# New cost estimates and one bank less for waiting scores in a list scheduler that fixes every engine's order

## The diff under test

It alters the numbers of `WORK`, by which the simulation orders the steps, in 25 of its entries, and sets `HELD` from 6 to 5. No instruction's shape, data or count is touched; what can differ is the order of the steps on each engine, the bank that each uses, and which of DVE and ACT copies a transposed tile of the wide attentions (the entry `"any"`).

```diff
--- before.py
+++ after.py
@@ -45,27 +45,27 @@
 PARTS.update({("hT", phase): 2 for phase in (0, 6, 1, 2, 5, 3, 4, 10)})
 
 WORK = {
-    ("scores", "x"): [("PE", .616), ("DVE", .792)], ("scores", "self"): [("PE", .8), ("DVE", .56)],
-    ("scores", "cross"): [("PE", .85), ("DVE", .56)], "again": [("PE", .32), ("ACT", .45)],
-    ("flipped", "self"): [("PE", 1.15), ("ACT", .42)], ("flipped", "cross"): [("PE", .9), ("ACT", .5)],
+    ("scores", "x"): [("PE", .88), ("DVE", .72)], ("scores", "self"): [("PE", .88), ("DVE", .56)],
+    ("scores", "cross"): [("PE", .85), ("DVE", .56)], "again": [("PE", .288), ("ACT", .45)],
+    ("flipped", "self"): [("PE", .92), ("ACT", .42)], ("flipped", "cross"): [("PE", .9), ("ACT", .5)],
     ("probs", "x"): [("ACT", 1)], ("divide", "x"): [("DVE", .75)], ("probsT", "x"): [("PE", .48), ("any", .55)],
-    ("values", "x"): [("PE", 1.85), ("DVE", .7)], ("values", "self"): [("PE", 1.56), ("DVE", 3)],
-    ("values", "cross"): [("PE", 1.75), ("DVE", 2.2)], "ctxT": [("PE", .25), ("ACT", .4)], "masks": [("DVE", 1.76)],
+    ("values", "x"): [("PE", 1.85), ("DVE", .7)], ("values", "self"): [("PE", 1.3), ("DVE", 3)],
+    ("values", "cross"): [("PE", 1.75), ("DVE", 2.2)], "ctxT": [("PE", .175), ("ACT", .4)], "masks": [("DVE", 1.6)],
     "pos": [("DVE", 2.5)], "rot": [("PE", .7), ("DVE", .3)], "begin": [("POOL", 9)],
-    "stats": [("DVE", 1.04), ("POOL", .72)], "norm": [("DVE", .38)], "kproj": [("PE", .9), ("ACT", .48)],
-    "vproj": [("PE", .665), ("ACT", .6)], "qproj": [("PE", 1.76), ("ACT", .6)],
+    "stats": [("DVE", .88), ("POOL", .72)], "norm": [("DVE", .38)], "kproj": [("PE", .9), ("ACT", .6)],
+    "vproj": [("PE", .95), ("ACT", .6)], "qproj": [("PE", 1.76), ("ACT", .6)],
     "ff1": [("PE", 1.76), ("ACT", .65, "gelu")], "qk": [("PE", 3.75)], "rotary": [("DVE", 2.4)],
-    "zero": [("POOL", 1.2)], "zeroq": [("POOL", 1.4)], "halves": [("POOL", .8)], "v": [("PE", 1.76), ("ACT", .7)],
-    "stackT": [("PE", .48), ("ACT", .6)], "ckv": [("PE", .9)], "ksplit": [("DVE", 2)], "cq": [("PE", .81)],
-    "qsplit": [("DVE", .6)], "memw": [("PE", .36), ("ACT", .4)], "gmem": [("PE", .9), ("ACT", .4)],
-    "mq": [("PE", .9), ("ACT", .42)], "mdivide": [("DVE", .9)], "mctx": [("PE", .9)],
+    "zero": [("POOL", 1.2)], "zeroq": [("POOL", 1.4)], "halves": [("POOL", 1)], "v": [("PE", 1.76), ("ACT", .7)],
+    "stackT": [("PE", .624), ("ACT", .6)], "ckv": [("PE", .9)], "ksplit": [("DVE", 2.4)], "cq": [("PE", .9)],
+    "qsplit": [("DVE", .78)], "memw": [("PE", .3), ("ACT", .4)], "gmem": [("PE", .9), ("ACT", .4)],
+    "mq": [("PE", .9), ("ACT", .42)], "mdivide": [("DVE", .9)], "mctx": [("PE", .63)],
     "mscores": [("PE", .99), ("DVE", .75), ("ACT", 1.05)], "mprobsT": [("PE", .48), ("ACT", .6)],
-    "mvalues": [("PE", .9), ("ACT", .42)], "mgate": [("PE", 1.3), ("DVE", .75), ("ACT", .6, "sigmoid")],
+    "mvalues": [("PE", .9), ("ACT", .42)], "mgate": [("PE", 1.69), ("DVE", .75), ("ACT", .66, "sigmoid")],
     "fuse": [("DVE", 2.9), ("POOL", .75)], "fused": [("DVE", .45)],
-    "gateup": [("PE", 3.5), ("ACT", .336, "silu"), ("DVE", 1.2)], "down": [("PE", 2.4), ("DVE", .43)],
-    "ff2": [("PE", 1.584), ("DVE", .43)], "out": [("PE", 1.76), ("DVE", .516)],
-    ("out", 2): [("PE", .36), ("DVE", .43)], "gateup tail": [("PE", 1.8), ("ACT", .42, "silu"), ("DVE", 1.2)],
-    ("hT", 1): [("PE", .275), ("DVE", 1.9)], ("hT", 5): [("PE", .25), ("DVE", 1.9)],
+    "gateup": [("PE", 2.8), ("ACT", .42, "silu"), ("DVE", 1.2)], "down": [("PE", 2.4), ("DVE", .43)],
+    "ff2": [("PE", 1.76), ("DVE", .43)], "out": [("PE", 1.76), ("DVE", .387)],
+    ("out", 2): [("PE", .45), ("DVE", .301)], "gateup tail": [("PE", 1.8), ("ACT", .42, "silu"), ("DVE", .96)],
+    ("hT", 1): [("PE", .25), ("DVE", 1.9)], ("hT", 5): [("PE", .25), ("DVE", 1.71)],
     ("hT", 3): [("PE", .25), ("ACT", .65)], "hT": [("PE", .25), ("ACT", 1.1)],
 }
 
@@ -306,7 +306,7 @@
 TURNS = [at for b in range(0, B, SLOTS) for at in ((0, b), (0, b + 1), (1, b), (1, b + 1), (2, b), (2, b + 1), (4, b), (4, b + 1))]
 
 
-SLACK, HELD = 0.1, 6
+SLACK, HELD = 0.1, 5
 
 CHAINS = {"hT", "mscores", "mprobsT", "mvalues", "mgate", "mctx", "mq", "cq", "stackT", "again", "out"}
```

## The computation

```python
# layers 0 and 3 (16 heads of 64)
q, k, v = split_heads(layernorm(x) @ Wq * scale), *split_heads(media @ Wkv)
attn = softmax(where(media_mask, q @ k.T, neg_inf))
x = x + tanh(attn_gate) * (attn @ v) @ Wo
x = x + tanh(ff_gate) * gelu(layernorm(x) @ W1) @ W2
# layer 1 (16 heads of 16, then 16 heads of 8)
mixed = where(vm, rms(x) @ v_qkv, rms(x) @ l_qkv)        # rotary on q and k
x = x + where(vm, ctx @ v_dense, ctx @ l_dense)          # ctx: causal softmax(q k) v
x = x + cross(rms(x) @ cq_w, encoder @ ckv_w) @ cdense_w
x = x + where(vm, v_mlp(rms(x)), l_mlp(rms(x)))          # silu(gate) * up, 688 wide
# layer 2
m = memory @ W_mem
c = softmax(x @ m.T / 16) @ m
x = rmsnorm(x + sigmoid([x, c] @ W_gate + b_gate) * c)
```

## The kernel as it stood

| | before |
|---|---|
| median of 3 runs | 901.77 us |
| profiled execution, its own time | 901.77 us |
| span of its trace | 899.6 us |
| PE busy | 862.4 us (96%) |
| PE weight loads busy | 651.4 us (72%) |
| DVE busy | 520.7 us (58%) |
| ACT busy | 423.0 us (47%) |
| POOL busy | 64.9 us (7%) |
| mean granted clock of PE | 0.991 |
| instructions | 16748 |

### Its profile

One profiled execution on the slowest core, in us unless ns is written; L12 is line 12 of the kernel. 1 busy time (PEld: TensorE's weight loads), 2 busy tenths in 40 slices (PEclk: granted clock), 3 DMA queues, 4 the chain that ended last, 5 costly groups with the idle time before them and its releaser, 6 DMA issues.

```text
span 899.6 us, 16748 instructions
## 1 busy us (share of the span) xinstructions
PE 862.4 (96%) x6150; PEld 651.4 (72%) x6150; DVE 520.7 (58%) x1926; ACT 423.0 (47%) x1076; POOL 64.9 (7%) x105
## 2 busy tenths in 40 slices
PE   6999999889899999999999999999998999999998
PEld 4778767556567888777877777776665778877777
DVE  2865654656655156886328776366557333488851
ACT  3866525232442427766138583332343415378631
POOL 2210110100000000000000101000000000000000
PEclk9999999999999999999999999999989999999999
DMA  8500210500000003011230001132000000200000
GB/s 272 186 2 1 94 47 1 190 2 1 3 1 2 0 7 100 1 52 51 78 117 1 1 23 73 47 122 69 2 2 1 1 1 1 94 1 1 1 1 23
DMA packets 23247, 37.68 MB, mean 42 GB/s; under 512 B 2400, under 2 KB 17328, under 8 KB 23168
## 3 DMA queue, kind: packets, MB, share of 16 engines
q1 hardware_dynamic: 20656, 29.97, 10.0%
q0 software_dynamic: 912, 3.51, 1.1%
q10 hardware_dynamic: 1600, 3.15, 1.0%
HBM read 35.57 MB, written 1.05 MB: 41 GB/s over the span
## 4 chain that ended last, share of the span: by engine, by line
PE 87%; DVE 6%; ACT 3%; issue 2%; DMA 1%; POOL 0%; SPq 0%; ACTq 0%; DVEq 0%
PE bank L1057 32%; PE bank L1070 17%; PE bank L962 9%; PE bank L1034 7%; PE bank L1007 6%; PE bank L1046 6%; PE bank L986 3%; PE bank L1079 3%; PE bank L1119 1%; DVE unread L1573 1%; ACT probs L1358 1%; DVE qc_tmp L1551 1%; PE bank L996 1%; DMA x<-x 1%; PE bank L1158 1%
## 5 line engine op out<-in xcount | busy, mean ns | idle before, releaser
L1358 ACT ACTIVATE probs<-masked,negmax 128x256 f32<-128x256 f32 x256 | 127.1, 500 | 46.7 <-DVE negmax L1573 28.0
L1573 DVE CUSTOM_DVE_ANT_0 masked<-bank,media 128x256 f32<-128x256 f32 x256 | 96.5, 420 | 57.7 <-ACT probs L1358 28.8
L1591 DVE TENSOR_SCALAR probs<-probs,rsum 128x256 f32<-128x256 f32 x256 | 79.2, 352 | 4.6
L1418 POOL TENSOR_TENSOR rstd<-ms,half 128x1 f32<-128x1 f32 (+1 forms) x60 | 35.1, 584 | 625.9 <-DVE ms L1480 423.1
L1376 ACT ACTIVATE probsT<-bank 128x512 f32<-128x512 f32 (+1 forms) x128 | 60.2, 556 | 30.7 <-PE bank L996 16.1
L1057 PE MATMUL bank<-hT,w_gu 128*128 128x256 f32 x320 | 72.8, 382 | 1.4 <-DVE hT L1545 1.4
L1007 PE MATMUL bank<-ident,probs 128*128 128x128 f32 x512 | 70.5, 276 | 1.1 <-ACT kT L1265 1.0
L1007 PEld LDWEIGHTS bank<-ident,probs 128*128 128x128 f32 x512 | 57.8, 140 | 18.7 <-issue 14.2
L1057 PEld LDWEIGHTS bank<-hT,w_gu 128*128 128x128 f32 x320 | 59.8, 190 | 13.0 <-issue 3.3
L962 PE MATMUL bank<-kT,qT 64*128 64x256 f32 x512 | 66.6, 393 | 0.0
L1265 ACT ACTIVATE probsT<-bank 128x512 f32<-128x512 f32 x89 | 49.0, 592 | 27.4 <-PE bank L1007 27.4
(11 more groups left out here) (173 smaller groups left out, 1368.8 us busy)
## 6 DMA issues: line engine op xcount, KB each, us to landing
w<-L_W SPq DMA_DIRECT2D x8, 1024.0 KB, 6.6
w_kv<-L_Wkv SPq DMA_DIRECT2D x6, 512.0 KB, 4.5
w_q<-L_Wq SPq DMA_DIRECT2D x3, 1024.0 KB, 7.5
w_o<-L_Wo SPq DMA_DIRECT2D x3, 1024.0 KB, 5.6
w_gu<-L_v_gate SPq DMA_DIRECT2D x2, 688.0 KB, 4.2
w_gu<-L_l_gate SPq DMA_DIRECT2D x2, 688.0 KB, 5.5
w_gu<-L_v_up SPq DMA_DIRECT2D x2, 688.0 KB, 7.3
w_gu<-L_l_up SPq DMA_DIRECT2D x2, 688.0 KB, 8.6
```

The source lines that it names most:

```text
L1358: last = nc.scalar.activation(probs[:, m % PROBS, t, :], masked[:, m % MASKED, t, :], ACT.Exp, bias=negmax[:, m % SMALL, t:t + 1], scale=-1.0,
L1418: nc.gpsimd.tensor_tensor(rstd[:, s, rows], ms[:, s, rows], half[:, rows], ALU.pow).then_inc(rstd_ready, 1)
L1573: last = nc.vector.tensor_tensor_reduce(out=less, in0=bank_of(step)[:, t * T:t * T + cols], in1=mask, scale=1.0, scalar=BIG, op0=ALU.add, ...
L1591: last = ts(p_t, p_t, rsum[:, m % SMALL, t:t + 1], None, ALU.mult)
```

## Timing with the edit

The edit cost 0.58% of the run time.

| | before | after |
|---|---|---|
| median | 901.71 us (7 runs, 899.63 to 903.34) | 906.44 us (7 runs, 904.47 to 910.28) |
| ratio, 95% interval | | 1.0058 (1.0039 to 1.0078) |
| profiled execution, its own time | 901.77 us | 906.99 us |
| span of its trace | 899.6 us | 905.0 us |
| PE busy | 862.4 us | 864.5 us |

The change cost 4.7 us on the medians. In the two traces the span grew by 5.4 us: 3.3 us of idle PE, and 2.1 us because the same 6150 matmuls were busy for longer at a slightly lower granted clock.

The account below looks back on a forecast made before the run. The prediction took PE to bound the kernel nearly everywhere, with only its 37.2 us of idle time able to move. From 901.8 us it took 4 us won in the narrow attentions and 1 us lost elsewhere: 898.8 us, range 889 to 912.

Parts of the forecast that it names:

- PE bounds the kernel and only its idle time can move: Whole kernel: PE's 862.4 us of work can't change, only its idle 899.6 - 862.4 = 37.2 us can.
- the self and narrow cross attentions would give back a quarter of their idle 17.1 us, 4 us: Two windows idling 10.6 and 6.5 us: more filler between scores and turning of queries wins back about 4 us.
- HELD at 5 would leave more banks for filler work: Narrow attentions: one more bank for other steps; 4 score banks start only with one other held, not two; unsized.
- about 1 us would be lost elsewhere: Outside the two windows of self and narrow cross attention: a loss of about 1 us.
- the new numbers correct some estimates and spoil others, and so make another order of the same quality,: Cost table: wide scores 1.04 us, from 0.616 to 0.88; gate and up 3.76, from 3.5 to 2.8; no systematically better model.
- a step of gate and up: Projection step of 16 matmuls, reckoned at 0.235 us each, 3.76 us; the table goes from 3.5 to 2.8.
- The way named as the strongest to the other side: Narrow attentions: later scores unfilled, each second of 32 four-head groups 0.5 us later, +8 to 910 us; slower by over 0.2%: 0.39.

## Afterwards

### Why the prediction was wrong

The prediction said 898.8 us, faster; 906.44 us was measured. The main cause: the new cost numbers make the scheduler put the steps of batches 2 and 3 in an order in which PE more often has too little other work while DVE or ACT has to finish something for it. PE's idle time between 540 and 720 us went from 7.9 to 12.2 us; outside that stretch it fell by 1.0 us. The largest part is where batch 3 begins its self attention. Between the first scores and the turning of their queries, which needs the row maxima from DVE, there stood 2.6 us of PE work before, 1.6 us of it batch 2's, and PE waited for nothing; now only 0.8 us of the next scores stand there and PE waits 1.8 us. With a wait of 0.2 us behind it that makes 2.0 us. The rest are 1.3 us in batch 2, where DVE does other work in the middle of the maxima, and 2.0 us of waiting for ACT's copy of a transposed input, less 0.9 us of another wait that went away.

With the new numbers used for batches 2 and 3 alone the kernel took 907.60 us (ratio 1.0070); used for batches 0 and 1 alone, 900.77 us (0.9975). With one old number altered for the second pair, which brings the same waits about, it took 908.16 us (1.0062); with nearly all the new numbers there, but these waits avoided, 899.58 us (0.9993). That shows the cause as a whole; how the time is shared among the three places isn't shown by a run, as each of these kernels has all of them or none.

- **That PE bounds the kernel and only its idle time can move** held, but for the clock. Of the 4.7 us, 3.3 us are idle time, by the traces and by a fit at equal granted clock, and about 1.2 us are a clock lower by 0.002. The prediction named the clock only as something that might worsen a loss, and gave it no term.
- **That the self and narrow cross attentions would give back a quarter of their idle 17.1 us, 4 us** is the step that failed. Of the two windows that the prediction added up, the one from 180 to 270 us stayed at 10.5 us, and the one from 630 to 720 us went from 6.5 to 9.0 us. The prediction put all 7.3 us of waiting for the row maxima to these windows, but 3.9 us were in the first and only 0.7 us in the second (one wait of 2.65 us lay ahead of both, at 165.86 us). In the first pair the old order already had the bad placement, with the same wait of 1.8 us: there 4 us could be won, but the new order left that place as it was. In the second pair the old order had the better one, so that 4 us could be lost, and 2.5 us of them were. The prediction had a reason for the gain only in HELD, and none for where the new numbers would put these steps.
- **That HELD at 5 would leave more banks for filler work** was wrong. With the new numbers no effect of HELD was measured (1.0058 with 5, 1.0054 with 6). With the old ones it costs 1.14%, for it brings about the same waits, larger: PE waited 5.9 us for the row maxima between 540 and 720 us, against 0.7 us.
- **That about 1 us would be lost elsewhere** had the wrong sign. PE's idle time in the first 540 us fell by 1.2 us, and the new numbers in the first pair alone made the kernel 0.25% faster (0.04 to 0.46%).
- **That the new numbers correct some estimates and spoil others, and so make another order of the same quality,** held for the first pair and for the kernel with four entries put back. But "the same quality" hid the spread: among the orders tried here, the times at equal clock run from 899.9 to 910.4 us. One estimate was read from the wrong row: for a step of gate and up the prediction took the matmuls of another projection (3.76 us). Its own row gives 72.8 / 320 x 16 = 3.64 us, still nearer to the old 3.5 than to the new 2.8:

```profile
L1057 PE MATMUL bank<-hT,w_gu 128*128 128x256 f32 x320 | 72.8, 382 | 1.4 <-DVE hT L1545 1.4
```

- **The way named as the strongest to the other side**, that PE would find nothing to fill the narrow attentions with, came nearest to what happened, but not for the reason given (scores that start later because HELD is lower), not in every second group of four heads, and at 4.7 us, not 8. The wait for the row maxima that the prediction named as the first idle time did grow, from 7.3 to 9.2 us in the whole span; the wait for ACT's copies of transposed inputs, which it didn't name, grew more, from 1.2 to 5.5 us.

The Trainium skill, "Perfetto Trace Analysis", Optimization Strategy, advises to find the gaps of the limiting engine and what it waits for in them, and says that regimes with different limits may gain from being interleaved. The traces agree: the gaps of PE between 540 and 720 us held the loss, and this stretch, in which one batch's work can fill the other's waits for DVE and ACT, idled 7.9 us before and 12.2 us once there was less filler at those places.

### What to carry to other kernels

Where a static order is computed from a cost table, a small change of one number can flip several placements: judge a new table by the order it writes, at the few places where an engine waits for a round trip through another, and not by whether its numbers are nearer to measured ones. Before forecasting a gain from a reordering, compare stretches of the trace that do the same work: the better of two twins shows what the old order has to lose, the worse one what there is to win. Compare runs at equal granted clock before a difference of half a per cent is put down to the schedule.

### What the runs showed that was not expected

- **The clock makes several microseconds between runs of one kernel.** The kernel that uses the new numbers for batches 2 and 3, but for four old entries, took 896.3 to 897.9 us in its five runs at a granted clock of 0.998 and 906.7 to 908.7 us in its four at 0.981. The kernel before took 898.2 and 898.8 us at 0.994 and 908.4 us at 0.981. The slow stretches in the traces lie in the self and narrow cross attentions, where PE idles for about a tenth of the time: before, the 16 matmuls of a step of transposed scores take 0.94 us at 638.94 us and 1.76 us at 648.30 us, and the mean granted clock from 645 to 660 us is 0.66. The Trainium skill, "TensorE: Matmul & The Clock Gate", What's actually happening, says that the clock has two levels, 1.2 and 2.4 GHz, chosen by how busy PE has been; the trace agrees, with durations nearly doubled. The same place says that the slow phase at the start varies from run to run and costs less than 1% of a typical span. Here the first 22.5 us have a granted clock of 1.00, the slow stretches come later, and runs of one kernel differ by up to 12.3 of 896.3 us, 1.4%; no trace of a run at 0.998 shows which of the stretches it is without.
- **HELD has no measured effect with one table and costs 1.14% with the other.** So a knob of the scheduler has no price of its own.
- **A low clock hides idle time.** Where DVE sets the pace, slower matmuls only fill more of the wait. With the one altered number, 16 matmuls of scores in batch 3 took 0.94 us and PE then waited 0.95 us for DVE; in the kernel after, at a low clock, the same 16 took 1.67 us and the wait was 0.22 us: 1.89 us both times. So idle times of traces at different clocks compare only roughly. It may be why the kernel with four entries put back has 2.0 us less idle PE in its trace than before and the same time at equal clock (901.9 against 902.0 us), for its trace was taken at 0.981; how much idle time it has at a high clock isn't shown by any run. Nor is it shown why the new numbers in the first pair alone save 2.1 us at equal clock with only 0.6 us less idle PE.
